# A transformer layer on one core: the gate's way to all rows, the order of the setup, and the loop and gathers of the final block

### Which function is being tuned?

```python
K = (ctx @ Wk + bk); V = (ctx @ Wv + bv); Q = (layernorm(x) @ Wq + bq)
energy = jnp.abs(energy_coeffs).mean(axis=-1)
energy = energy / (energy.max(axis=-1, keepdims=True) + 1e-08)
gate = (energy > THRESHOLD).astype(scores.dtype) * 0.9 + 0.1
scores = Q @ K.T / sqrt(32) * gate[:, None, None, :]        # one factor for each key
x = x + tanh(g_xattn) * (softmax(scores) @ V @ Wo + bo)
# experts, on layernorm(x): two shared ones (here one of width 512) and the best 2 of 16
out = (silu(flat @ wg_s) * (flat @ wu_s)) @ wd_s            # shared, summed
out = out + sum_k weight_k * expert_k(flat)                 # 2 routed rows for each token
x = x + tanh(g_ffn) * out
```

### What was edited?

In the setup, K's weights are loaded, split and used ahead of V's, and K's first chunk is projected ahead of V's tiles. The gate still goes to memory for the later batches, but batch 0's is spread over the partitions by a matmul with one row of ones and copied out of PSUM by ScalarE. The small tables and Wo are loaded one chunk earlier, and the product bv @ Wo is split in two and stands among the first scores. In the final block, the rows and gathers of light group 1 move from the first step to the second, and TensorE's code becomes a loop of four passes. No other arithmetic changes.

```diff
-SETUP = ("XT0", "XT1", "Q0", "Q1", "V0", "V1", "K0a", "K0b", "K1a", "K1b", "K2a", "K2b", "V2", "K3a", "K3b", "SH0", "V3")
+SETUP = ("XT0", "XT1", "Q0", "Q1", "K0a", "K0b", "V0", "V1", "K1a", "K1b", "K2a", "K2b", "V2", "K3a", "K3b", "SH0", "V3")
...
+            sp.dma_start(wk_tmp, wk.rearrange("(c p) n -> p c n", p=P)).then_inc(wk_in, 16)
             sp.dma_start(wv_tmp, wv.rearrange("(c p) n -> p c n", p=P)).then_inc(wv_in, 16)
-            sp.dma_start(wk_tmp, wk.rearrange("(c p) n -> p c n", p=P)).then_inc(wk_in, 16)
...
-                if c == 1:
+                if c == 0:
                     sp.dma_start(bv_col[:, :], bv).then_inc(tabs_in, 16)
...
+            act.wait_ge(wk_in, 16)
+            for d in range(DC):
+                act.activation(wk_hi[:, d, :], wk_tmp[:, d, :], ACT.Copy).then_inc(wk_hi_done, 1)
             act.wait_ge(wv_in, 16)
             for d in range(DC):
                 act.activation(wv_hi[:, d, :], wv_tmp[:, d, :], ACT.Copy).then_inc(wv_hi_done, 1)
             act.wait_ge(gate_ready, 1)
-            act.dma_start(gate_dram, gate_b[0:B, :]).then_inc(gate_out, 16)
-            act.wait_ge(wk_in, 16)
-            for d in range(DC):
-                act.activation(wk_hi[:, d, :], wk_tmp[:, d, :], ACT.Copy).then_inc(wk_hi_done, 1)
-            act.wait_ge(gate_out, 16)
-            act.dma_start(gate_b[:, :], gate_dram[0:1, :].broadcast_to([P, S])).then_inc(gate_loaded, 16)
+            act.dma_start(gate_dram, gate_b[0:B, :]).then_inc(energy_out, 16)
+            act.wait_ge(gate_spread, 1)
+            act.wait_ge(energy_out, 32)
+            act.activation(gate_b[:, :], st_pair[:, 0:S], ACT.Copy).then_inc(gate_loaded, 16)
+            for name in KEYS[:2]:
+                key_high(0, name, -1)
             for kt in range(2):
                 copy_values(0, kt, -1)
-            for name in KEYS[:6]:
+            for name in KEYS[2:6]:
                 key_high(0, name, -1)
...
             for d in range(DC):
-                pe.wait_ge(ctx_lo_done[d % 2], d // 2 + 1)
+                pe.wait_ge(wk_lo_done, d + 1)
+                project_k(0, "K0a", -1, (d, d + 1))
+            project_k(0, "K0b", -1, (0, 4))
+            pe.wait_ge(gate_ready, 1)
+            at = 0
+            for w in HALF_N:
+                ins = nc.tensor.matmul(st_pair[:, at:at + w], ident[0:B, 0:1].broadcast_to([B, P]), gate_b[0:B, at:at + w],
+                                       start=True, stop=True)
+                at += w
+            ins.then_inc(gate_spread, 1)
+            for d in range(DC):
                 pe.wait_ge(wv_lo_done, d + 1)
                 project_v(0, -1, (d, d + 1))
             project_v(1, -1, (0, 4))
-            for d in range(DC):
-                pe.wait_ge(wk_lo_done, d + 1)
-                project_k(0, "K0a", -1, (d, d + 1))
-            for name in ("K0b", "K1a", "K1b", "K2a", "K2b"):
+            for name in ("K1a", "K1b", "K2a", "K2b"):
                 project_k(0, name, -1, (0, 4))
...
             score_rows(0, 2, 1)
+            bias_product((0, 2))
             score_rows(0, 3, 0)
             score_rows(0, 3, 1)
+            bias_product((2, 4))
             turn_shift(0, 0, -1)
...
-            pe.wait_ge(tabs_in, TABS)
-            for i in range(DC):
-                ins = nc.tensor.matmul(pv[:, :], bv_col[:, i:i + 1].broadcast_to([P, P]), wo_sb[:, i, :],
-                                       start=(i == 0), stop=(i == DC - 1))
-            ins.then_inc(bvwo_done, 1)
...
-            for l in range(RING):
-                load_light(l)
+            load_light(0)
             for s in range(HEAVY):
+                if s == 1:
+                    load_light(1)
...
-                for l in range(RING) if s == 0 else range(RING + s - 1, min(RING + s, HEAD)):
+                for l in ((0,), (1, 2), (3,), ())[s]:
...
-            for g in range(HEAVY):
+            with pe.Fori(0, HEAVY) as g:
```

More of the change, by code:

```diff
@@ L183, in attention_phase @@
         energy_in = sem("energy_in")
-        gate_out = sem("gate_out")
+        gate_spread = sem("gate_spread")
         gate_ready = sem("gate_ready")
@@ L984, in _ @@
             for d in range(DC):
-                dve.wait_ge(wv_hi_done, d + 1)
-                nc.vector.tensor_tensor(wv_lo[:, d, :], wv_tmp[:, d, :], wv_hi[:, d, :].bitcast(F32), ALU.subtract)\
-                    .then_inc(wv_lo_done, 1)
+                dve.wait_ge(wk_hi_done, d + 1)
+                nc.vector.tensor_tensor(wk_lo[:, d, :], wk_tmp[:, d, :], wk_hi[:, d, :].bitcast(F32), ALU.subtract)\
+                    .then_inc(wk_lo_done, 1)
             dve.wait_ge(energy_in, 16)
@@ L997, in _ @@
             for d in range(DC):
-                dve.wait_ge(wk_hi_done, d + 1)
-                nc.vector.tensor_tensor(wk_lo[:, d, :], wk_tmp[:, d, :], wk_hi[:, d, :].bitcast(F32), ALU.subtract)\
-                    .then_inc(wk_lo_done, 1)
+                dve.wait_ge(wv_hi_done, d + 1)
+                nc.vector.tensor_tensor(wv_lo[:, d, :], wv_tmp[:, d, :], wv_hi[:, d, :].bitcast(F32), ALU.subtract)\
+                    .then_inc(wv_lo_done, 1)
             for name in KEYS[:4]:
@@ L1347, in _, with bias_product @@
             project_v(1, -1, (0, 4))
-            for d in range(DC):
-                pe.wait_ge(wk_lo_done, d + 1)
-                project_k(0, "K0a", -1, (d, d + 1))
-            for name in ("K0b", "K1a", "K1b", "K2a", "K2b"):
+            for name in ("K1a", "K1b", "K2a", "K2b"):
                 project_k(0, name, -1, (0, 4))
             project_v(2, -1, (0, 4))
+            def bias_product(rows):
+                pe.wait_ge(tabs_in, TABS)
+                for i in range(*rows):
+                    ins = nc.tensor.matmul(pv[:, :], bv_col[:, i:i + 1].broadcast_to([P, P]), wo_sb[:, i, :],
+                                           start=(i == 0), stop=(i == DC - 1))
+                if rows[1] == DC:
+                    ins.then_inc(bvwo_done, 1)
             pe.wait_ge(ones_in, 16 * 3)
```

### What does the profiler show before the change?

How to read it: one execution, slowest core, us unless ns; L and a number is a source line. 1 busy time by engine, 2 the same in 40 slices (tenths; PEclk the granted TensorE clock), 3 DMA queues, 4 the chain that set the end, 5 groups by cost and what they waited for, 6 DMA issues and landing times. The chain is left out here.

```text
span 2014.3 us, 40479 instructions
## 1 busy us (share of the span) xinstructions
PE 1921.4 (95%) x12469; PEld 1495.3 (74%) x12470; DVE 1109.4 (55%) x1765; ACT 784.2 (39%) x1557; POOL 1221.2 (61%) x1383
## 2 busy tenths in 40 slices
PE   6899999999999999999999999998879899999798
PEld 5687877878777787877878787786658766666587
DVE  4566565655656566565656556565347533333277
ACT  3345454444545444454444545444432122222000
POOL 2367677776867777676776867775522433332462
PEclk9899999999999999999999999999889999999799
DMA  7763837557493754838466483756144454444786
GB/s 211 207 164 110 249 99 202 141 151 202 112 242 102 186 155 134 234 99 220 118 174 167 131 243 100 198 143 180 50 161 166 164 159 143 148 141 131 206 239 205
DMA packets 171274, 331.82 MB, mean 165 GB/s; under 512 B 20294, under 2 KB 69446, under 8 KB 170582
## 3 DMA queue, kind: packets, MB, share of 16 engines
q1 hardware_dynamic: 154316, 285.79, 49.8%
q0 software_dynamic: 10800, 33.30, 6.0%
q10 hardware_dynamic: 6112, 12.13, 1.8%
HBM read 214.83 MB, written 115.80 MB: 164 GB/s over the span
## 5 line engine op out<-in xcount | busy, mean ns | idle before, releaser
L946 DVE TENSOR_REDUCE neg_max<-score 112x1 f32<-112x750 f32 x508 | 476.6, 938 | 552.0 <-PE score L1255 550.4
L652 ACT ACTIVATE probs_t<-st_pair 125x448 f32<-125x448 f32 x768 | 413.8, 541 | 503.1 <-PE st_pair L1281 500.2
L521 POOL TENSOR_TENSOR acc<-acc,probs_t 125x448 f32<-125x448 f32 x256 | 309.1, 1208 | 54.1 <-ACT probs_t L652 52.9
L1281 PE MATMUL st_pair<-q_stack,k_stack 98*125 98x224 f32 x1536 | 330.5, 297 | 1.7 <-ACT probs_t L652 1.3
L1216 PE MATMUL proj<-ctx_hi,weights 128*128 128x376 f32 (+1 forms) x1024 | 329.0, 346 | 0.0
L523 POOL TENSOR_TENSOR acc<-acc,probs_t 125x448 f32<-125x448 f32 x256 | 295.0, 1152 | 20.1
L1281 PEld LDWEIGHTS st_pair<-q_stack,k_stack 98*125 98x125 f32 x1536 | 265.9, 188 | 53.9 <-issue 23.5
L1255 PE MATMUL score<-k_stack,q_stack 96*112 96x512 f32 x1016 | 282.2, 359 | 19.5 <-DMA k_stack<-k_parts 10.2
L1226 PE MATMUL proj<-weights,ctx_hi 128*125 128x512 f32 x768 | 248.6, 405 | 2.2 <-issue 2.2
L513 POOL TENSOR_TENSOR acc<-probs_t 125x448 f32<-125x448 f32 x128 | 145.7, 1140 | 169.2 <-PE pv L1334 152.7
L1255 PEld LDWEIGHTS score<-k_stack,q_stack 96*112 96x112 f32 x1016 | 159.3, 178 | 71.7 <-issue 48.6
(11 more groups left out here) (241 smaller groups left out, 2764.4 us busy)
## 6 DMA issues: line engine op xcount, KB each, us to landing
k_stack<-k_parts SPq DMA_DIRECT2D x192, 375.0 KB, 6.4
ctx_raw<-in_ctx_t SPq DMA_DIRECT2D x64, 375.0 KB, 10.2
k_parts<-k_hi SPq DMA_DIRECT2D x64, 375.0 KB, 6.4
k_parts<-k_lo SPq DMA_DIRECT2D x64, 375.0 KB, 7.1
y_slots<-y_sb SPq DMA_DIRECT2D x71, 256.0 KB, 3.0
q_stack<-q_parts SPq DMA_DIRECT2D x64, 224.0 KB, 4.8
gu_sb<-in_w_gu ACTq DMA_DIRECT2D x4, 2048.0 KB, 15.2
x_in<-in_x SPq DMA_DIRECT2D x16, 448.0 KB, 9.3
```

Source lines behind the costliest of these rows:

```text
L521: nc.gpsimd.tensor_tensor(both, both, tiles(c, p, pair, 0), ALU.add).then_inc(half_added, 1)
L652: act.activation(probs_t[0:KW, (c * PHASES + p) % 2, u % HC, :], st[u % 2][0:KW, 0:2 * L], ACT.Exp)\
L946: nc.vector.tensor_reduce(neg_max[:, h // HC % 2, h % HC, t:t + 1], score_place(b, h, t)[0:QW, 0:S], axis=AX.X, op=ALU.max, negate=True).t ...
L1281: ins = nc.tensor.matmul(st[u % 2][0:KW, k * L:(k + 1) * L], k_stack[0:SHIFTED, h, kt * KW:(kt + 1) * KW], q_stack[0:SHIFTED, h, :], start ...
```

### How fast was the old version?

| | before |
|---|---|
| time, median of 3 | 2010.88 us (2009.51 to 2011.35) |
| the profiled execution | 2016.03 us |
| its span | 2014.3 us |
| TensorE busy (matmul) | 1921.4 us, 95% |
| VectorE busy | 1109.4 us, 55% |
| ScalarE busy | 784.2 us, 39% |
| GpSimd busy | 1221.2 us, 61% |
| data moved | 331.82 MB, mean 165 GB/s |

### What did the forecast say?

TensorE, busy 95% of the attention and expert phases, was taken as the bound, leaving gains only in the setup and the final block's beginning: 2010.9 - 5 - 10, about 1996 us, between 1987 and 2005.

### Faster or slower?

About level: a run takes 0.35% less time than it did.

| | before | after |
|---|---|---|
| time, median of 8 | 2010.59 us (2006.77 to 2012.45) | 2003.94 us (1996.48 to 2005.99) |
| ratio | | 0.9965, 95% interval 0.9952 to 0.9979 |
| profiled execution, its span | 2016.03 us, 2014.3 us | 2002.79 us, 2001.1 us |
| final block, from TensorE's first matmul to the end of the span | 148.2 us | 142.1 us |

The kernel became faster by 6.7 us; 15 were forecast. The two profiled spans differ by 13.2 us, twice as much, and must not be set against each other whole: the profiled execution of before took 5.4 us more than the median of its kernel. From the issue of the load of the third batch's x (146.14 us before, 145.45 after) to that of the last batch's (1279.40 and 1273.41) the attention runs unchanged code, and 5.3 us of the difference lie there. So each stage is compared by itself.

What follows compares the result with a forecast made beforehand.

Steps and rivals of the forecast that it cites:

- the setup's (5 us): Setup: first score about 2.8 us earlier and bias product mostly hidden, about 2.5 us; put at -5 us.
- the end's (10 us): Final block, first group: some 18 us lost beside gathers; 16 instead of 24 should give 10 us back, not all.
- the later groups execute a loop that has been fetched: Final block, groups behind the first: TensorE's loop code is already fetched after the first pass; no loss counted there.
- the sentence on the slower side: Final block: if each pass fetched again, 18 us starved in the second and another in the third; about 2020 us, chance 0.06.
- instructions that arrive slowly beside the gathers: Final block, first group: TensorE's instructions arrive slowly during GpSimd's gathers, one matmul every 1.4 us; some 18 us lost.
- a gain in the setup reaches the end: Setup to end of kernel: the setup's 5 us were subtracted in full from the total time.
- TensorE's spreading brings the scaled keys to about 33 us: Setup: K's weights first and gate spread by TensorE (some 1.5 us, fitting into the wait) put scaled keys near 33.
- the bias product among the first scores: Setup: the product holding TensorE over 3 us from 70.92 mostly disappears among waits for VectorE's maxima; about 2.5 us.
- 2.8 us for the first score: Setup: first score near 48 instead of 50.99, about 2.8 us earlier.

### Why was the prediction right in direction and wrong in size?

The direction was right and the measured time lies in the range, near its upper end, but the size was more than twice too large: 15 us were forecast and 6.7 measured. Both terms were too large: the setup's (5 us) and the end's (10 us).

**The main cause of the outcome** is the run of gathers in the final block, which was shortened in the first of its four groups and lengthened in the second. In each of the six kernels with light gathers, 16 or 24 followed one another in the first group, 1.25 to 1.28 us apart; TensorE, ScalarE and VectorE came nearly to a stop before the run's end, and TensorE was free again 2.6 to 4.4 us after the last had been issued. Cutting that run from 24 to 16 brought the first group from 49.0 to 40.2 us. With the eight light gathers that were moved, the second group has 16 in a row itself, and rose from 30.7 to 34.9 us. With the light gathers left out altogether, so that eight was the most in a row, the second and third group lasted 30.7 us each, the block 129.6 us instead of 142.1, and the kernel took 1991.1 us. With the moved gathers alone the kernel took 2001.6 us, with the loop alone 2010.9 us, the kernel before beside them 2012.4 us (and 2009.5 us beside the one without light gathers).

The number in a row is not the whole rule. In the third group 24 to 32 gathers followed one another, 1.5 to 1.6 us apart; by the group's length nothing was lost to them in the whole change, with the moved gathers alone and with the second batch's x loaded earlier (30.7 us each), 1.2 us in the kernel before, 3.1 with the loop alone and 4.4 with the final block's part alone.

**The end's step that failed** is "the later groups execute a loop that has been fetched", by which the groups behind the first were counted as undisturbed. The first group's gain, taken at 10 us, was 8.8, although its start at the lower clock (0.50 granted) cost some 2.6 us. The forecast named the run of up to 24 gathers in the second pass only in the sentence on the slower side, and tied it to the fetching of code. The moved gathers stalled the second group with the loop (34.9 us) and with TensorE's code written out (32.4 us): in the changed kernel 4.3 us were given back there, and the block gained 6.1 us.

**The cause given for the stall**, instructions that arrive slowly beside the gathers, is not borne out. In the kernel before, the list of DMA queues (packets, MB, share of 16 engines) from 1884 to 1902.5 us, the whole of TensorE's stall, has data alone and not one packet of code:

```profile
q0 software_dynamic: 1404, 3.98, 79.0%
q1 hardware_dynamic: 188, 0.35, 6.8%
q10 hardware_dynamic: 66, 0.05, 1.0%
```

The next packet of TensorE's code came between 1908 and 1912 us, so TensorE went on at 1902.2 with code that it held already. For the whole block the list has, for the kernel with the moved gathers and TensorE's code written out, and for the changed kernel with the loop:

```profile
q8 instruction: 5, 0.08, 0.3%
```

```profile
q8 instruction: 2, 0.03, 0.1%
```

A second queue of code, q14, has 3 packets in either. Five packets became two, and both kernels stalled in the second group. In that group of the changed kernel TensorE stalled at 1916.5 us, though from 1899 to 1935 us the same list again has data alone:

```profile
q0 software_dynamic: 1488, 4.29, 43.7%
q1 hardware_dynamic: 2361, 4.58, 42.8%
q10 hardware_dynamic: 155, 0.14, 2.4%
```

The Trainium skill, "Runtime: NRT & Kernel Launch", section "Instruction fetch mechanics", says that code is fetched in blocks of 16 KiB over a DMA queue of its own, and that a taken branch to a block not held makes the engine wait for it. By that, a pass of the loop costs a wait where its first block is no longer held. The trace agrees with the size of the block (16 KiB, as 0.03 MB in two packets) and shows no such wait: two packets served four passes, and the third pass begins at 1934.12, right behind the down product of 1933.88.

What holds three engines up at once stays open; shown is that without the light gathers TensorE does not stall. Whether it is their issue or their traffic was not separated. In the kernel before, the busy share of the DMA engines was 1.02 to 1.09 in every window of 2 us from 1870 to 1898 and 0.04 in the one from 1900, just ahead of the release at 1902.2. Full DMA engines for a shorter time did not do it: without the light gathers the share was 1.02 to 1.10 from 1862 to 1876 us, and TensorE waited for nothing. Nor was it tested whether the recording of the engines' instructions for the profile has a part in it.

**The setup's step that failed** is that a gain in the setup reaches the end. That TensorE's spreading brings the scaled keys to about 33 us was right (32.70), and the bias product among the first scores saved about what was said. Of 1.5 us instead of 2.8 for the first score the cause is the keys' way through memory, which took 16.8 us from the scaling instead of 15.2 (32.70 to 49.47, 35.81 to 50.99); the lead was down to 1.6 us when the stored keys were loaded back (issued at 41.86 instead of 43.45). The lead at the first transposed score was 3.9 us against 5 forecast (6.2 in the profile of the kernel without light gathers, which has the same setup). It then shrank at a wait that the forecast never looked at: VectorE works in order and stopped 3.56 us for the second batch's x, TensorE 3.40 us for the maximum behind it. TensorE's first turn of x in the fourth batch came at 266.1 us in the changed kernel and at 264.9 in the one without light gathers; in five kernels with the old setup it came at 267.5 to 268.3. So 1.4 to 3.3 us of the lead were left. With the second batch's x loaded earlier it came at 264.2, another 0.7 to 1.9 us sooner.

**The sum** is then: setup some 2 us (1.8 against the profile of before) instead of 5, block 6.1 instead of 10, together about 8, from single profiled executions; the interval of the measured gain is 4.2 to 9.7 us (from the ratio's interval times 2010.6).

Three things are left open. Whether the middle batches really run shorter behind the new setup (1127.4 to 1129.2 us in three kernels that have it, 1128.1 to 1133.3 in five with the old one, the same code) can't be told from single profiles. The block's length varies by several microseconds for the same code, 137.0 to 144.2 us; why a later group stalls for none, two or five microseconds was not traced further. And the change itself put the loads of the small tables and of Wo ahead of the keys' second chunk: the load that brings that chunk back was issued at 56.52 us instead of 53.26, and TensorE waits 3.17 us for keys at 63.94. What these loads cost there, and putting them back, was not tried.

### What carries over to other kernels?

Before work is moved from a crowded stretch to a quiet one, ask whether it makes the quiet one crowded: in the kernel before, the second group had eight gathers, a pause of 9.1 us and then eight more beside it, and lasted 30.7 us; after the change 16 followed one another without the pause, and it lasted 34.9 us. Measure the parts of a change alone: the moved gathers by themselves were as fast as the whole (2001.6 and 2003.9 us). A lead won in a setup is kept only if all that the next stage waits for comes earlier too; look for the load that an in-order engine meets next. And where unchanged code differs by 5 us between two profiled executions, compare stage by stage, on marks of the engine that bounds the kernel.

### What did the runs show of the hardware?

- Not one engine but three stood still beside a run of gathers: in the kernel before, VectorE did nothing from 1878.6 to 1902.3 us (until 1885.9 it also lacked ScalarE's result) and was then released within 0.2 us of TensorE and ScalarE. TensorE was let through one or two matmuls each 0.7 to 2.8 us, also in the middle of an accumulation, in which it had nothing to wait for. VectorE's row of the release:

```profile
1902.31 0.62 DVE L2663 TENSOR_TENSOR hid_s<-silu_s,up_bank 128x448 f32<-128x448 f32 x1 [23.68 <-remote]
```

- GpSimd's rows end when the gathers are issued: the last one ended at 1897.84 us in the kernel before, and TensorE was free at 1902.2. The Trainium skill, "Perfetto Trace Analysis", section "DMA Instruction — SWDGE (GPSIMD)", says that the profiler's end for these is the end of the descriptors' generation and not of the transfer. The trace agrees: from 1897.9 to 1903 us the software queue still moved 0.45 MB.
- A loop of TensorE's whose waits are computed from its counter cost nothing that could be measured once it ran: 30.68 us for its third pass, and 30.69 us for an undisturbed group written out. The wait ahead of its first matmul was 1.79 to 1.82 us, and 1.59 us written out.
